# A fused cross-attention kernel: L0's softmax sums by products with ones, and products and MLP in smaller steps

## The chip, the cores and the metric

The kernel runs on one core of a Trainium2 chip. The metric is the device time of one execution in microseconds, the median of several executions. Lower is better.

## The reference

Sixteen independent units (the batch, `x` of 16 x 128 x 256 floats, `ctx` of the same shape) pass through four attention layers. What matters here is L0 and how its result goes on:

```python
# L0 (stage a and the first part of stage b); h = concat(ctx, x)
q  = x @ q_w + q_b;  k, v = h @ kv_w + kv_b          # 16 heads of 16 features, 256 keys
attn = softmax(mask(q k^T / 16))
attn_out = (attn @ v) @ out_w + out_b + x
out = rmsnorm(attn_out) * postnorm_w
out = gelu(out @ mlp_w1 + b1) @ mlp_w2 + b2 + x      # 256 -> 1024 -> 256
# L1 (stages b, c): 32 heads over 8 KV heads on that result, layernorm
# L2, L3 (stage d): two small attentions with ctx
```

## The kernel before

All engines run hand-ordered programs. A unit passes through stages a (L0's attention), b (L0's output MLP and L1's projections), c (L1's attention) and d (L2 and L3). Four or so units are under way at once: while unit u is in stage a, unit u-1 is in b and c, and the one before in d. What each engine does next is decided by a table: `TURNS` gives each step a time on each engine, `STARTS` an offset for each unit, and `PLAN` sorts all steps of an engine by the sum. The numbers are only an order. A step's function waits on semaphores and issues its instructions, so an engine that has to wait holds up all that stands behind it.

PSUM is three rings of banks: three for stream a, three for stream b (which stage d shares), two for stream c. `places()` walks TensorE's plan and gives each product the next bank of its ring. `wait_bank` holds a product until the tile that had the bank last has been read.

Stage a of a unit, in order: `a_project` (0 for the queries, 1 for the keys); a split of both into three bf16 parts, which go through DRAM into another layout (`a_gather`); `a_scores` in eight steps, each followed by a maximum on VectorE (L952); the maxima are split (`a_split`), turned (`a_maxima`, L522) and sent by DMA into a row of the queries; `a_values`; `a_weights` in eight steps, each followed by an exponential on ScalarE (L797); `a_attend`, the products of weights and values (L543), 32 of them, each with 32 columns of output of which 16 are values, one is the sum of the weights and 15 are nothing; `a_turn` and `a_join`, which turn the result, divide by the sums and turn it back; `a_out` (`wo0`) and the norm `a_norm`.

Stage b: `b_norm` (L572, then n_t on ScalarE, L818), `b_up` in two steps of four tiles each with a gelu behind every tile (L825), `b_down` in two steps (L588), `b_turn` (L596), `b_project` and its split (`b_stack`). Stage c: `c_scores` in eight steps, each of four products (L620) with four masked maxima on VectorE (L1015); `c_maxima` (L627); `c_weights` in eight steps (L634, L1033, L843); `c_attend`; `c_turn`, `c_join`, `c_out`, `c_norm`.

In the trace one f32 product is two records, and one bf16 product one. L464 is the line of `dense`, a helper for products of two terms; the tile names tell what it makes.

## Time and profile before

| | |
|---|---|
| time, median of 3 | 730.95 us (730.93 to 731.47) |
| time of the profiled execution | 729.43 us |
| its span in the trace | 727.6 us |
| TensorE busy | 627.8 us, 86% |
| VectorE busy | 480.0 us, 66% |
| ScalarE busy | 395.5 us, 54% |
| GpSimd busy | 154.6 us, 21% |

The span is from the first to the last instruction; the profiled execution's own time is 1.8 us longer. After the first two units the trace repeats itself: one unit enters and one leaves every 40.2 us. This is called the period below.

### The profile page before, as it was taken

The page shows a single profiled execution, that of the slowest core. Times are in us where ns is not written, and L with a number is a line of the kernel's source. Part 1 is how long each engine was busy: PE and PEld are TensorE (multiplying, and loading weights), DVE is VectorE, ACT ScalarE, POOL GpSimd, SP SyncE. Part 2 cuts the span into 40 slices and gives each one's busy share as a digit, 9 for nine tenths or more (in the row PEclk, how much of TensorE's full clock was granted, in tenths as well). Part 3 has the DMA queues.
Part 4 walks back from the last instruction along what each step waited for, and adds up shares of the span by engine and source line. Part 5 has one row for each costly group of instructions (what it writes and reads, how often), then busy time and mean ns, then how long its engine had stood idle before and what let it go on. Part 6 is the DMA issues. An engine that isn't in the chain of part 4 may idle for free.

```text
span 727.6 us, 15301 instructions
## 1 busy us (share of the span) xinstructions
PE 627.8 (86%) x5200; PEld 467.2 (64%) x5200; DVE 480.0 (66%) x2185; ACT 395.5 (54%) x965; POOL 154.6 (21%) x213
## 2 busy tenths in 40 slices
PE   2497988999999999999998999999999989979586
PEld 2274756676676767677776767676776767657344
DVE  4313568586776767686867767676868677674653
ACT  2053463847464665748474646648484746556142
POOL 6012030312222221302222212213022222111000
PEclk8588899999999999999999999999999999999678
DMA  5906152433414161433335151524334341501100
GB/s 140 326 8 146 41 120 80 105 98 89 119 45 121 48 154 55 121 86 107 102 82 127 36 129 48 150 59 114 94 101 108 85 118 35 136 25 32 49 9 29
DMA packets 74077, 66.84 MB, mean 92 GB/s; under 512 B 38913, under 2 KB 65041, under 8 KB 71057
## 3 DMA queue, kind: packets, MB, share of 16 engines
q1 hardware_dynamic: 74000, 65.88, 34.9%
q8 instruction: 42, 0.69, 0.4%
q14 instruction: 35, 0.28, 0.1%
HBM read 49.14 MB, written 15.99 MB: 90 GB/s over the span
## 4 chain that ended last, share of the span: by engine, by line
PE 43%; DVE 34%; issue 8%; ACT 7%; DMA 4%; POOL 2%; SPq 0%; DVEq 0%; ACTq 0%; POOLq 0%
DVE m L952 10%; DVE masked L1015 8%; PE bank_b L588 8%; PE bank_a L464 8%; PE bank_b L464 7%; PE bank_c L644 4%; ACT L825 2%; DVE p L1033 2%; PE bank_a L543 2%; ACT up L825 2%; PE bank_c L634 2%; PE bank_c L620 2%; DVE m L1015 1%; POOL rs L1165 1%; DVE m L1080 1%
## 5 line engine op out<-in xcount | busy, mean ns | idle before, releaser
L1015 DVE CUSTOM_DVE_ANT_0 masked<-bank_c,m_l 128x128 f32<-128x128 f32 x512 | 112.7, 289 | 13.5 <-issue 13.5
L1033 DVE TENSOR_TENSOR p<-bank_c,m_s 128x512 f32<-128x512 f32 x128 | 86.3, 685 | 31.5 <-PE bank_c L634 30.8
L952 DVE TENSOR_REDUCE m<-bank_a 128x2 f32<-128x512 f32 x128 | 80.2, 681 | 17.7 <-PE bank_a L515 17.7
L797 ACT ACTIVATE p<-bank_a 128x512 f32<-128x512 f32 x128 | 65.5, 611 | 45.9 <-PE bank_a L532 45.6
L843 ACT ACTIVATE p<-p 128x512 f32<-128x512 f32 x128 | 75.7, 625 | 14.1 <-DVE p L1033 13.3
L588 PE MATMUL bank_b<-w_down,up 128*128 128x256 f32 x256 | 61.4, 383 | 3.0 <-ACT up L825 2.9
L515 PE MATMUL bank_a<-k0s,q0s 97*128 97x256 bf16 x256 | 43.3, 288 | 23.7 <-DMA k0s<-k0d 14.3
L464 PEld LDWEIGHTS bank_b<-n_t,w_up 128*128 128x128 f32 x512 | 61.1, 196 | 2.2 <-ACT n_t L818 1.1
L464 PE MATMUL bank_b<-n_t,w_up 128*128 128x128 f32 x512 | 62.4, 280 | 0.0
L620 PE MATMUL bank_c<-k1s,q1s 72*128 72x128 bf16 x512 | 50.1, 227 | 12.5 <-DVE m L1015 10.1
L588 PEld LDWEIGHTS bank_b<-w_down,up 128*128 128x128 f32 x256 | 47.3, 190 | 17.2 <-ACT up L825 8.8
L1145 POOL TENSOR_TENSOR q0f<-q0f,q0p 128x256 f32<-128x256 f32 x16 | 10.7, 668 | 201.1 <-ACT q0p L779 201.1
L515 PEld LDWEIGHTS bank_a<-k0s,q0s 97*128 97x128 bf16 x256 | 21.0, 99 | 50.4 <-issue 26.8
L620 PEld LDWEIGHTS bank_c<-k1s,q1s 72*128 72x128 bf16 x512 | 31.9, 100 | 32.0 <-DVE m L1015 19.9
L634 PE MATMUL bank_c<-q1s,k1s 75*128 75x512 bf16 x128 | 45.5, 396 | 4.6 <-DMA q1s<-m1t 3.0
L1015 DVE DVE_READ_ACCUMULATOR2_ANT m<- 128x1 f32 x512 | 44.0, 86 | 0.0
L532 PE MATMUL bank_a<-q0s,k0s 100*128 100x128 bf16 x512 | 42.3, 225 | 1.7 <-DMA q0s<-m0t 1.4
L1190 POOL TENSOR_TENSOR rs<-ve,power 128x1 f32<-128x1 f32 x16 | 11.5, 719 | 137.2 <-DVE ve L1061 137.2
L1145 POOL TENSOR_TENSOR q1f<-q1f,q1p 128x256 f32<-128x256 f32 x16 | 10.7, 671 | 134.6 <-ACT q1p L837 134.6
L888 ACT ACTIVATE p<-bank_b,m3s 128x128 f32<-128x128 f32 x16 | 5.9, 368 | 61.5 <-DVE m3s L1100 61.5
L825 ACT ACTIVATE up<-bank_b,cols 128x128 f32<-128x128 f32 x128 | 35.0, 383 | 3.6 <-PE bank_b L464 3.4
L464 PE MATMUL bank_a<-wv,h_t 128*128 128x256 f32 x128 | 36.3, 432 | 0.0
(164 smaller groups left out, 1298.3 us busy)
## 6 DMA issues: line engine op xcount, KB each, us to landing
q1s<-q1d SPq DMA_DIRECT2D x48, 192.0 KB
k0d<-k0p SPq DMA_DIRECT2D x16, 384.0 KB, 2.8
k0s<-k0d SPq DMA_DIRECT2D x16, 384.0 KB, 4.3
h_t<-in_both_t SPq DMA_DIRECT2D x16, 256.0 KB, 2.7
k0s<-k0d SPq DMA_DIRECT2D x16, 256.0 KB, 5.1
q0d<-q0p SPq DMA_DIRECT2D x16, 192.0 KB, 2.3
q0s<-q0d SPq DMA_DIRECT2D x16, 192.0 KB, 2.8
q1d<-q1p SPq DMA_DIRECT2D x16, 192.0 KB, 2.3
```

The costliest lines, as they stand in the source:

```text
L464: mm = pe.matmul(dst, lhs(t), rhs(t), start=(t == 0), stop=(t == KT - 1))
L515: mm = pe.matmul(tile("a", u, A_S + n)[:, (h % 2) * 2 * P:(h % 2 + 1) * 2 * P], q0s[0:S0 + 1, slot, h, :], k0s[0:S0 + 1, slot, h, :], star ...
L532: mm = pe.matmul(tile("a", u, k)[:, (h % 4) * P:(h % 4 + 1) * P], k0s[0:R0, slot, h, s * P:(s + 1) * P], q0s[0:R0, slot, h, :], start=True ...
L588: mm = pe.matmul(tile("b", u, B_DOWN)[:, 0:H], up[:, m, :], w_down[:, m, :], start=(m == 0), stop=(m == MT - 1))
L620: mm = pe.matmul(tile("c", u, C_S + n)[:, g * P:(g + 1) * P], q1s[0:S1, slot, n * G1 + g, :], k1s[0:S1, slot, n, :], start=True, stop=True)
L634: pe.matmul(tile("c", u, C_ST + n)[:, :], k1s[0:R1, slot, n, :], q1s[0:R1, slot, n * G1:(n + 1) * G1, :].rearrange("r g q -> r (g q)"), st ...
L797: act.activation(p0[:, s, 4 * g:4 * g + 4, :].rearrange("p h q -> p (h q)"), tile("a", u, k)[:, :], ACT.Exp, scale=1.0 / D0).then_inc(read ...
L825: ins = act.activation(up[:, m, :], tile("b", u, B_UP + n)[:, (m % 4) * P:(m % 4 + 1) * P], ACT.Gelu_apprx_tanh, bias=b_up[:, m:m + 1])
L843: act.activation(rows, rows, ACT.Exp).then_inc(s_exp1, 1)
L952: dve.tensor_reduce(m0[:, 2 * n:2 * n + 2], tile("a", u, A_S + n)[:, :].rearrange("p (h n) -> p h n", h=2), AX_X, ALU.max, negate=True).th ...
L1015: ins = dve.tensor_tensor_reduce(masked[:, PLACE["c", u, C_S + n] % BANKS["c"], g, :], tile("c", u, C_S + n)[:, g * P:(g + 1) * P], m_l[:, ...
L1033: dve.tensor_tensor(p1[:, n * G1:(n + 1) * G1, :], tile("c", u, C_ST + n)[:, :].rearrange("p (g s) -> p g s", g=G1), m_s[:, u % SLOTS, :]. ...
```

## The change

For L0, `a_attend` becomes four steps. Steps 0 and 2 multiply the weights with the values of heads 0 to 7 and 8 to 15, steps 1 and 3 with a pattern of ones, so that each partition of the result holds one feature and, in the other half of the bank, the same partition holds the sum of that feature's head. Two heads share 32 partitions: the even head's values stand in columns 0 to 15 and the odd head's in 16 to 31, with zeros beside them. There are 64 products instead of 32. VectorE then takes the reciprocal of 128x256 sums (it was 128x16) and multiplies, and what comes out is already in the layout that `a_out` needs: the two turns on TensorE (six transposes) and two copies on ScalarE are gone. The MLP's `b_up` and `b_down` become four steps of two tiles each, `c_attend` two. The table is new throughout: the numbers of all steps have changed.

```diff
-A_Q, A_K, A_V, A_S, A_M, A_ST, A_PV, A_OT, A_FT, A_OUT = 0, 1, 2, 3, 11, 12, 20, 21, 22, 23
-B_KV, B_NT, B_UP, B_DOWN, B_XT, B_Q, B_V = 0, 1, 2, 4, 5, 6, 7
+A_Q, A_K, A_V, A_S, A_M, A_ST, A_PV, A_OUT = 0, 1, 2, 3, 11, 12, 20, 21
+B_KV, B_NT, B_UP, B_DOWN, B_XT, B_Q, B_V = 0, 1, 2, 6, 7, 8, 9
...
-    ("a_attend", (), dict(pe=12437, act=12356)),
-    ("b_load", (), dict(sp=12609)),
-    ("a_turn", (), dict(pe=12775, dve=12928)),
-    ("a_join", (), dict(pe=13059, act=13496)),
+    ("a_attend", (0,), dict(pe=15967)),
+    ("a_attend", (1,), dict(pe=16163)),
+    ("a_attend", (2,), dict(pe=16353)),
+    ("a_attend", (3,), dict(pe=16673, dve=16718)),
...
-            def a_attend(u):
-                wait_read(pe, "a", u, A_ST + 7)
-                wait_read(pe, "a", u, A_V)
-                wait_bank(pe, "a", u, A_PV)
-                for g in range(4):
+            def a_attend(u, n):
+
+                rows, sums = n // 2, n % 2
+                wait_read(pe, "a", u, A_ST + 5 + 2 * rows)
+                if n == 0:
+                    wait_read(pe, "a", u, A_V)
+                    wait_bank(pe, "a", u, A_PV)
+                at = (KT * sums + rows) * P
+                for i in range(2):
                     for s in range(2):
                         for c in range(4):
-                            mm = pe.matmul(tile("a", u, A_PV)[32 * c:32 * c + 32, g * P:(g + 1) * P], v0[:, u % SLOTS, s, 4 * g + c, :],
-                                           p0[:, s, 4 * g + c, :], start=(s == 0), stop=(s == 1), tile_position=(0, 32 * c))
-                mm.then_inc(made["a"], 1)
...
+                            h = 8 * rows + 2 * c + i
+                            left = ones[:, i, :] if sums else v0[:, u % SLOTS, s, h, :]
+                            mm = pe.matmul(tile("a", u, A_PV)[32 * c:32 * c + 32, at:at + P], left, p0[:, s, h, :], start=(i + s == 0),
+                                           stop=(i + s == 2), tile_position=(0, 32 * c))
...
-                for m in range(4 * n, 4 * n + 4):
-                    mm = dense(tile("b", u, B_UP + n)[:, (m % 4) * P:(m % 4 + 1) * P], lambda t: w_up[:, t, m * P:(m + 1) * P], lambda t: n_t[:, t, :])
+                for m in range(2):
+                    mm = dense(tile("b", u, B_UP + n)[:, m * P:(m + 1) * P], lambda t: w_up[:, t, (2 * n + m) * P:(2 * n + m + 1) * P], lambda t: n_t[:, t, :])
                 mm.then_inc(made["b"], 1)
...
-                dve.reciprocal(rc0[:].unsqueeze(2), heads[:, :, D0:D0 + 1]).then_inc(s_rc0, 1)
+            def a_attend(u, n):
+                if n < 3:
+                    return
+                before_made(dve, "a", u, A_OUT)
+                dve.wait_ge(s_pv0, u + 1)
+                dve.reciprocal(rc0[:], tile("a", u, A_PV)[:, H:2 * H]).then_inc(s_rc0, 1)
                 dve.wait_ge(s_rc0, u + 1)
-                dve.tensor_tensor(o0[:].rearrange("p (h d) -> p h d", h=NH0), heads[:, :, 0:D0],
-                                  rc0[:].unsqueeze(2).broadcast_to([P, NH0, D0]), ALU.mult).then_inc(read_of("a", u, A_OT), 1)
+                dve.tensor_tensor(f0t[:].rearrange("p t q -> p (t q)"), tile("a", u, A_PV)[:, 0:H], rc0[:],
+                                  ALU.mult).then_inc(read_of("a", u, A_PV), 1)
```

Three places of the new order are shown. The first is on TensorE, from the last `c_scores` of one unit (bank_c<-k1s,q1s) to `a_out` (wo,f0t) of the next; p,v are L0's products with the values, h_t,wq and h_t,wk its projections, h_t,wkv `b_keys`, and ctx_d `d_context`. Before:

```order
L620 MATMUL bank_c<-k1s,q1s 128x128 x4
L464 MATMUL bank_b<-h_t,wkv 128x128 x2
L620 MATMUL bank_c<-k1s,q1s 128x128 x4
L543 MATMUL bank_a<-p,v 32x128 x32
L677 MATMUL bank_b<-ctx_d,wk 32x256 x2
L620 MATMUL bank_c<-k1s,q1s 128x128 x4
L696 MATMUL bank_b<-x,wq 32x128 x2
L551 MATMUL bank_a<-ident,o0t 128x128 x4
L464 MATMUL bank_a<-h_t,wq 128x128 x4
L558 MATMUL bank_a<-ident,o 128x128 x2
L627 MATMUL bank_c<-ident_bf,m1p 96x128
L464 MATMUL bank_a<-wo,f0t 128x256 x2
```

The same place in the changed kernel, where one step of p,v and one of `c_scores` stand ahead of the first row:

```order
L554 MATMUL bank_a<-p,ones 32x128 x16
L622 MATMUL bank_c<-k1s,q1s 128x128 x4
L554 MATMUL bank_a<-p,v 32x128 x16
L622 MATMUL bank_c<-k1s,q1s 128x128 x4
L554 MATMUL bank_a<-p,ones 32x128 x16
L469 MATMUL bank_a<-h_t,wq 128x128 x4
L469 MATMUL bank_b<-h_t,wkv 128x128 x2
L679 MATMUL bank_b<-ctx_d,wk 32x256 x2
L681 MATMUL bank_b<-wv,ctx_d 128x128 x2
L469 MATMUL bank_a<-wo,f0t 128x256 x2
L698 MATMUL bank_b<-x,wq 32x128 x2
L629 MATMUL bank_c<-ident_bf,m1p 96x128
```

The products with weights are now dealt out one quarter between each of the last `c_scores`, `b_keys` and both parts of `d_context` stand behind them, and `a_out` comes before the turn of c's maxima instead of behind it.

The second place is the MLP on TensorE, with `c_weights` (bank_c<-q1s,k1s) between its parts. The rows of `b_up` and `b_down` run together, so that one row here can hold two steps. Before:

```order
L634 MATMUL bank_c<-q1s,k1s 128x512
L705 MATMUL bank_b<-k,q 128x256 x2
L634 MATMUL bank_c<-q1s,k1s 128x512 x2
L464 MATMUL bank_b<-n_t,w_up 128x128 x8
L679 MATMUL bank_b<-wv,ctx_d 128x128 x2
L464 MATMUL bank_b<-n_t,w_up 128x128 x8
L634 MATMUL bank_c<-q1s,k1s 128x512 x2
L588 MATMUL bank_b<-w_down,up 128x256 x4
```

And in the changed kernel:

```order
L707 MATMUL bank_b<-k,q 128x256 x2
L636 MATMUL bank_c<-q1s,k1s 128x512 x2
L469 MATMUL bank_b<-n_t,w_up 128x128 x8
L636 MATMUL bank_c<-q1s,k1s 128x512
L469 MATMUL bank_b<-n_t,w_up 128x128 x8
L636 MATMUL bank_c<-q1s,k1s 128x512 x2
L588 MATMUL bank_b<-w_down,up 128x256 x4
L636 MATMUL bank_c<-q1s,k1s 128x512
```

The order of the work hardly differs, but four tiles of `b_up` now take four places of the ring of three banks, so that the fourth stands on the bank of the first.

The third place is VectorE behind the last masked maximum of stage c. Before:

```order
L968 RECIPROCAL rc<-bank_a 128x16
L970 TENSOR_TENSOR o<-bank_a,rc 128x256
L1022 TENSOR_SCALAR m<-m 128x32
L923 CAST m1p<-m 128x32
L925 TENSOR_TENSOR m1r<-m,m1p 128x32
L927 CAST m1p<-m1r 128x32
L929 TENSOR_TENSOR m1p<-m1r,m1p 128x32
L1029 COPY m1t<-bank_c 96x128
L976 TENSOR_TENSOR y<-bank_a,res 128x256
```

And in the changed kernel:

```order
L968 RECIPROCAL rc<-bank_a 128x256
L970 TENSOR_TENSOR f0t<-bank_a,rc 128x256
L932 TENSOR_SCALAR mask_b<-mask_i 1x128
L1022 TENSOR_SCALAR m<-m 128x32
L920 CAST m1p<-m 128x32
L922 TENSOR_TENSOR m1r<-m,m1p 128x32
L924 CAST m1p<-m1r 128x32
L926 TENSOR_TENSOR m1p<-m1r,m1p 128x32
L976 TENSOR_TENSOR y<-bank_a,res 128x256
L1029 COPY m1t<-bank_c 96x128
```

The reciprocal is sixteen times as wide, and c's maxima are split behind it as before. Elsewhere, the transposes of stage d's weights (`d_turn`) have gone from ahead of `c_attend` to behind the first `a_scores`; VectorE's sum in `d_attend` from between the maxima of `a_scores` to behind them; and TensorE's `d_x` and `d_text_scores` from ahead of `a_maxima` to between it and the first `c_scores`. For the first unit, `fuse` (16 products of weights, once in the kernel) has gone from behind `b_norm` to ahead of `a_out`.

## Rows read from the trace of the kernel before

**Rows 1.** The page: TensorE's busy time, share and instructions.

```profile
PE 627.8 (86%) x5200; PEld 467.2 (64%) x5200; DVE 480.0 (66%) x2185; ACT 395.5 (54%) x965; POOL 154.6 (21%) x213
```

**Rows 2.** Busy time by stretch: start-up, and one period.

```profile
25.00:60.00 35.00, 29.86 (x210) 22.34 (x209) 9.84 (x26) 12.57 (x32) 4.97 (x7) 0.74 0.47 158
...
484.70:524.90 40.20, 37.28 (x328) 28.17 (x325) 29.34 (x136) 24.56 (x60) 9.26 (x13) 1.00 0.37 95
```

**Rows 3.** Timeline of TensorE: start, length, instruction, count, idle before it.

```profile
357.03 0.61 PE L620 MATMUL bank_c<-k1s,q1s 72*128 72x128 bf16 x8
...
358.62 0.40 PE L620 MATMUL bank_c<-k1s,q1s 72*128 72x128 bf16 x4 [0.30 <-DVE m L1015]
358.85 0.61 PE L532 MATMUL bank_a<-q0s,k0s 100*128 100x128 bf16 x8
...
362.04 0.40 PE L620 MATMUL bank_c<-k1s,q1s 72*128 72x128 bf16 x4
362.36 1.96 PE L543 MATMUL bank_a<-p,v 128*32 128x128 f32 x64
364.13 0.60 PE L677 MATMUL bank_b<-ctx_d,wk 128*32 128x256 f32 x4
...
365.83 1.06 PE L464 MATMUL bank_a<-h_t,wq 128*128 128x128 f32 x8
...
367.77 0.26 PE L627 MATMUL bank_c<-ident_bf,m1p 128*96 128x128 bf16 x1 [0.47 <-DVE m1p L929]
```

**Rows 4.** Timeline of TensorE around an earlier unit's products with weights.

```profile
81.75 1.96 PE L543 MATMUL bank_a<-p,v 128*32 128x128 f32 x64
83.63 0.40 PE L620 MATMUL bank_c<-k1s,q1s 72*128 72x128 bf16 x4
```

**Rows 5.** Groups by form: busy time, mean ns; idle before them.

```profile
L968 DVE RECIPROCAL rc<-bank_a 128x16 f32<-128x16 f32 x16 | 4.1, 257 | 11.0 <-PE bank_a L551 10.9
L1039 DVE RECIPROCAL rc<-bank_c 128x32 f32<-128x32 f32 x16 | 5.6, 348 | 6.2 <-PE bank_c L653 6.2
L797 ACT ACTIVATE p<-bank_a 128x512 f32<-128x512 f32 x128 | 65.5, 611 | 45.9 <-PE bank_a L532 45.6
```

**Rows 6.** Timeline of all engines, from the keys' projection to the MLP.

```profile
368.82 1.99 PE L464 MATMUL bank_a<-h_t,wk 128*128 128x256 f32 x8
...
370.85 0.84 ACT L784 ACTIVATE k0f<-bank_a,cols 128x256 f32<-128x256 f32 x2 [0.71 <-PE bank_a L464]
...
371.39 0.44 PE L572 MATMUL bank_b<-ident,y0n 128*128 128x128 f32 x2 [0.37 <-DVE y0n L982]
...
372.29 0.64 ACT L818 ACTIVATE n_t<-bank_b,cols 128x128 f32<-128x128 f32 x2
...
374.77 0.63 ACT L843 ACTIVATE p<-p 128x512 f32<-128x512 f32 x1 [0.41 <-DVE p L1033]
...
375.42 1.28 ACT L825 ACT_TABLE_LOAD   x1
...
376.72 2.18 ACT L825 ACTIVATE up<-bank_b,cols 128x128 f32<-128x128 f32 x8
...
378.01 1.97 PE L588 MATMUL bank_b<-w_down,up 128*128 128x256 f32 x8 [0.21 <-ACT up L825]
```

**Rows 7.** The same timeline, on to the next unit's first c_scores.

```profile
382.54 0.44 PE L596 MATMUL bank_b<-ident,x 128*128 128x128 f32 x2 [0.40 <-DVE x L988]
...
386.57 0.29 DVE L919 CAST q1p<-q1f 128x256 bf16<-128x256 f32 x1 [2.26 <-POOL q1f L1145]
...
387.33 2.48 DVE L952 TENSOR_REDUCE m<-bank_a 128x2 f32<-128x512 f32 x4 [0.46 <-PE bank_a L515]
...
391.17 0.41 DVE L1094 TENSOR_TENSOR x<-bank_b,x 128x256 f32<-128x256 f32 x1
...
394.33 0.24 PE L522 MATMUL bank_a<-ident_bf,m0p 128*48 128x128 bf16 x1 [0.36 <-DVE m0p L929]
...
397.19 0.61 PE L620 MATMUL bank_c<-k1s,q1s 72*128 72x128 bf16 x8
```

More of the change, by code:

```diff
@@ new lines @@
+    ("a_attend", (0,), dict(pe=15967)),
+    ("a_attend", (1,), dict(pe=16163)),
+    ("a_attend", (2,), dict(pe=16353)),
+    ("a_attend", (3,), dict(pe=16673, dve=16718)),
+    ("fuse", (), dict(pe=16682, act=16682)),
+    ("b_load", (), dict(sp=16884)),
+    ("b_keys", (), dict(pe=17040, act=17363)),
+    ("a_out", (), dict(pe=17389, act=17395, dve=17124)),
+    ("a_norm", (), dict(dve=17714, pool=17468)),
+    ("b_norm", (), dict(pe=18547, act=18011)),
+    ("b_up", (0,), dict(pe=18863, act=19013)),
@@ new lines @@
+    ("d_context", (1,), dict(pe=37329, dve=37581)),
+    ("d_query", (), dict(pe=37558, act=37714)),
+    ("d_scores", (), dict(pe=38664, act=38357, dve=38709)),
+    ("d_scale", (), dict(dve=41480)),
+    ("d_turn", (), dict(pe=42307, act=42137)),
+    ("d_context_keys", (), dict(pe=42778, act=44094)),
+    ("d_attend", (), dict(pe=43195, dve=43420)),
+    ("d_x", (), dict(pe=44167, act=44526)),
+    ("d_context_values", (), dict(pe=44263, act=44779)),
+    ("d_text_scores", (), dict(pe=44898, act=46680, dve=44898)),
@@ L164 @@
     "c_weights": lambda n: ("c", [C_ST + n]),
[L165 removed]
+    "c_attend": lambda half: ("c", [C_PV] if half == 0 else []),
     "c_turn": lambda: ("c", [C_TR]),
```

260 lines of the change are left out of this document (118 added, 142 removed).

## The prediction, made before the changed kernel was run

> **What bounds the kernel now.** I read the page first: TensorE is busy 86% of the span, the others far less [rows 1]. Then the stretches: once the first two units are through, every stretch of 40.2 us looks the same, with TensorE busy 37.28 us of it at the full granted clock, VectorE 29.34 and ScalarE 24.56 [rows 2]. So of a period TensorE does nothing in 2.9 us, and no other engine is near its limit. Then the chain of waits, which changes engine every few hundred nanoseconds: TensorE waits for VectorE's maxima, for the norm, for a gelu. The kernel is bound by TensorE's work in a fixed order, plus the waits that this order leaves. I therefore time one period from first `c_scores` to first `c_scores`, 357.03 to 397.19, in five legs [rows 3, 6, 7]:
>
> 1. to the turn of c's maxima, 367.77: 10.74
> 2. to the first `b_down`, 378.01: 10.24
> 3. to VectorE's first maximum of `a_scores`, 387.33: 9.32
> 4. to the turn of a's maxima, 394.33: 7.00
> 5. to the next first `c_scores`, 397.19: 2.86
>
> That makes 40.16. Fourteen such periods stand between a start of some 115 us and an end of some 50.
>
> **TensorE's added work.** The 64 records of products with values take 362.36 to 364.13, 1.77 us at the start of the next product [rows 3]. The products with ones have the same form and count, so +1.77. Six transposes go; two records of f32 with 128 columns cost what they cost in the queries' projection, 8 records in about 1.0 us [rows 3], and the transposes have one record each: -0.7. The MLP's and stage c's products are the same ones. Net +1.1 a period.
>
> To this comes switching. Before, the column-tiled products stood in one piece; now four quarters lie between full-width `c_scores`. Four `c_scores` products take 0.23 us when bf16 work of full width follows (358.62 to 358.85) and 0.32 when the tiled ones follow (362.04 to 362.36), and 64 tiled records take 1.77 when tiled work follows and 1.88 when `c_scores` does (81.75 to 83.63) [rows 3, 4]. A tour in and out so costs up to 0.20 us. There are three more tours: between 0 and 0.6 us. I take half, 0.10 a tour, because each of the 0.1 us has one row behind it and part may hide in a wait for VectorE. The Trainium skill (TensorEngine Tiling (Array Packing), Key Properties) says that a change of tiling mode drains TensorE, which speaks against just this interleaving. The trace agrees as far as the 0.09 and 0.11 us above go, and by that rule every tour pays in full, which would make the period 0.3 longer than I take it.
>
> **Leg 1, walked in the new order.** First `c_scores` at 0. ScalarE's exponentials can start at about 0.65 (one `c_scores`, one `a_weights`, the way through) and follow at 0.51 (65.5 us over 128) [rows 5]; the first quarter needs the sixth, done at 3.8, so it starts at 3.9. Each quarter is 0.89, the `c_scores` behind it 0.23, the tour 0.10: the fourth starts at 7.56 and ends at 8.45. Then the queries' projection 1.0, `b_keys` 0.5, the two parts of `d_context` 0.55 and 0.5: TensorE is free for `a_out` at 11.0. (`b_keys` and the second part are each half a query projection; the first is the row at 364.13.)
>
> VectorE meanwhile: last `c_scores` at 7.3, its four maxima done at about 8.6, then the reciprocal of 128x256. No row has it. 16 columns take 257 ns and 32 take 348 [rows 5], so 5.7 ns a column and 1.62 us for 256. It can't be under 0.42, the mean of the multiplication beside it, and if 348 ns over 32 columns were all slope it would be 2.78. I take 1.62, as the two rows differ in width alone. With the multiplication f0t is ready at 10.65, ahead of TensorE. At 2.78 it is 0.8 late a period, 11 us in all; that is in the range.
>
> `a_out` 0.95, `d_query` 0.35 (the same form as half of 364.13): the turn of c's maxima at 12.35. Leg 1 grows from 10.74 to 12.35, but has taken in `a_out`, half of `d_context` and `d_query`'s later place.
>
> **Leg 2.** The keys' projection starts 0.1 behind the turn. Before, it started at 368.82, ScalarE took up the keys at 370.85 (2.03 later), n_t at 372.29 (1.44), the table load for gelu at 375.42 (3.13, of which 0.41 was a wait for VectorE), the gelus at 376.72 (1.30) [rows 6]. The ScalarE list between is the same, so without the wait the gelus start 7.5 behind the keys' projection. Before, `b_up` had only two tiles of the bank ring, and `b_down` waited for the first four gelus [rows 6]. Now the fourth `b_up` stands on the first one's bank and can't begin before two gelus, 0.6 us: 8.1. By its products alone (n_t's second half, three steps of 0.9, one `c_weights`) TensorE would be there some 1.1 us earlier. Then that step 0.9, two `c_weights` 0.45: `b_down` at 9.45, or 9.55 from the turn, against 10.24. But measured from `a_out`, which now stands ahead of it, it is 10.85 against 10.1.
>
> **Legs 3 to 5.** In leg 3 the turn of d's weights no longer stands ahead of `a_scores`, so the 0.46 us that VectorE's first maximum waited for TensorE go; what is late next is the cast of q1p in front of it, which ended at 386.86 and itself waits for GpSimd [rows 7]. `b_keep`'s two copies now stand ahead of VectorE's last sum of `c_weights`, which makes the exponentials, and behind them q1p, about 0.25 later: 9.1. In leg 4 VectorE is nearly continuous, and its sum for d (391.17, 0.33 to the next) goes behind the split: 6.67. In leg 5 the transposes of x and `d_text_scores` come in, 0.22 and 0.45: 3.55, which also covers the DMA of the maxima as before.
>
> **The sum.** 12.35 + 9.55 + 9.1 + 6.67 + 3.55 = 41.22, against 40.16: +1.06 a period, 14.8 for fourteen. As a check: +1.1 of work and 0.3 of tours are 1.4, so the new order gives back 0.35 of the 2.9 us of waits.
>
> Start: unit 0 is alone, at a granted clock of 0.74 [rows 2]. The extra products cost up to 2.7 us there, `fuse` hides the reciprocal, and the fourth `b_up` waits for its bank too: +2. End: the turn of d's weights behind `c_attend` gives 0.6 back, `d_context` and `d_context_values` ahead of what is waited for take about as much; last period -0.3. In all 14.8 + 2 - 0.3 = +16.5. 727.6 + 16.5 = 744.1 of span, 1.8 around it as before, and the profiled execution was 1.5 under the median: 747.4. I say **748**.
>
> **Nothing-edits.** ScalarE loses two copies (about 1 us a period) and VectorE gains 1.36 us: both have 10 us free. Loads of h_t, x and the mask move past the DMA of c's maxima on SyncE's queue, now behind it; they are used a stage later. If this cover went, `c_weights` would start late, and with it the gelus. The keys' way through DRAM starts 0.1 behind the turn of c's maxima instead of 1.05, and `a_scores` needs it only at 18 us: hidden.
>
> **The rivals.**
>
> *The waits are given back (faster), 0.29.* The 2.9 us of waits are more than the 1.4 us added. The shorter way from weights to `a_out` (no copy, turn, division, turn, copy), the smaller MLP steps and the cover moved to where VectorE is slow could take most of them. For: five waits in the rows are of 0.2 to 0.5 us each right where the order has changed [rows 3, 6, 7]. Against: my walk finds leg 2 bound by ScalarE and the bank. If idle falls to 1.0 us the period is 37.28 + 1.4 + 1.0 = 39.7, fourteen give -6.9, with the start about 726. It decides if idle falls under 1.5 us a period.
>
> *It evens out, 0.06.* Idle falls to 1.5: within 0.2% of 731.
>
> *Everything is paid in full (much slower), 0.12.* Tours at 0.20 and f0t 0.8 late, or a `b_down` that waits for all gelus: +0.3 and +0.6 a period on top of 1.06, 27 us in all, about 760.
>
> *My walk, 0.53*: 748, from 739 (no tours, two small waits less) to 755.
>
> **How the numbers follow.** 0.2% (1.5 us) is about what a measurement of this kernel can tell from no change. Faster 0.29, same 0.06, slower 0.65. For 8 in 10 I go from 723, which leaves out a tenth of the faster side, to 762. The likeliest case's own range is 739 to 755.
>
> **What would show it.** In the profile after: period 41.2; reciprocal of 1.6 us; `a_out` starting with no wait for VectorE, 11 us behind the first `c_scores`; TensorE waiting around a microsecond for the second gelu ahead of the last quarter of `b_up`; TensorE busy about 38.5 of a period. I am wrong if that wait is missing (ScalarE reached the gelus sooner) or if first `c_scores` follow each other at under 40.2; or, on the other side, if f0t comes late.

## The result: slower by 3.3%

The changed kernel takes 754.94 us (median of four, 754.65 to 755.42); the kernel before took 730.94 beside it (730.61 to 731.47). The ratio is 1.0328, with a 95% interval from 1.0310 to 1.0346. I had forecast 748 with a range of 723 to 762 and gave "slower" 0.65. It came out in my likeliest case, the walk, and near that case's upper edge of 755. Ratios leave out executions that took over 1.5% longer than the fastest one of the same kernel, which touches a single one, in the last run below.

The page of the changed kernel, its engine rows (PE is TensorE's matrix products, PEld its weight loads, DVE VectorE, ACT ScalarE, POOL GpSimd):

```profile
span 752.8 us, 17139 instructions
PE 654.8 (87%) x6128; PEld 484.8 (64%) x6128; DVE 510.3 (68%) x2186; ACT 381.5 (51%) x933; POOL 155.5 (21%) x213
```

Against [rows 1], TensorE has 928 more records and is busy 27.0 us longer; the span grew by 25.2. VectorE has 30 us more, ScalarE 14 less. Of VectorE's 30, 24 are the wider reciprocal and 6 the scaling of y0n, which is looked at below.

Busy time in the five legs of one period after the change, from first `c_scores` to first `c_scores` (columns: length, then busy time and count of PE, weight loads, DVE, ACT, POOL, then TensorE's granted clock, DMA share, GB/s):

```profile
371.43:384.48 13.05, 12.53 (x222) 9.69 (x220) 11.30 (x84) 6.34 (x17) 0.00 (x0) 1.00 0.11 31
384.48:394.15 9.67, 8.46 (x55) 6.58 (x54) 5.39 (x16) 8.05 (x23) 4.24 (x5) 1.00 0.31 94
394.15:402.96 8.81, 8.52 (x54) 5.68 (x53) 5.67 (x15) 6.96 (x15) 1.62 (x3) 1.00 0.66 165
402.96:409.52 6.56, 5.74 (x40) 4.26 (x37) 6.32 (x16) 1.49 (x4) 2.04 (x3) 1.00 0.57 130
409.52:413.05 3.53, 3.53 (x20) 3.09 (x20) 2.69 (x9) 0.63 (x2) 1.41 (x2) 1.00 0.29 57
sum 41.62, PE 38.77 PEld 29.30 DVE 31.37 ACT 23.46 POOL 9.32; mean PE 7.75 PEld 5.86 DVE 6.27 ACT 4.69 POOL 1.86
```

This period is 41.62 us where the one of the prediction was 40.16. The same view over twelve whole periods, from the third unit's first `c_scores` to the fifteenth's, before and after:

```profile
156.16:637.86 481.70, 445.32 (x3889) 338.95 (x3888) 352.46 (x1633) 293.90 (x722) 110.88 (x157) 1.00 0.37 95
163.31:663.01 499.70, 464.79 (x4586) 351.60 (x4584) 375.60 (x1632) 282.25 (x697) 111.76 (x156) 1.00 0.35 91
```

A period is 41.64 us where it was 40.14. TensorE works 38.73 of it where it worked 37.11, so work grew by 1.62, and it idles 2.91 where it idled 3.03. (The 2.9 of [rows 2] come from a stretch cut at other points.) Of the waits only 0.12 us a period was given back. The clock is at its full level throughout.

TensorE's timeline in leg 1 and around the MLP (start, length, instruction, count, idle before it):

```profile
373.13 0.40 PE L622 MATMUL bank_c<-k1s,q1s 72*128 72x128 bf16 x4 [0.41 <-DVE m L1015]
...
375.16 0.39 PE L622 MATMUL bank_c<-k1s,q1s 72*128 72x128 bf16 x4
375.51 1.08 PE L554 MATMUL bank_a<-p,v 128*32 128x128 f32 x32
376.52 0.40 PE L622 MATMUL bank_c<-k1s,q1s 72*128 72x128 bf16 x4
376.85 1.08 PE L554 MATMUL bank_a<-p,ones 128*32 128x128 f32 x32
...
379.53 1.08 PE L554 MATMUL bank_a<-p,ones 128*32 128x128 f32 x32
380.54 1.16 PE L469 MATMUL bank_a<-h_t,wq 128*128 128x128 f32 x8
...
383.18 1.03 PE L469 MATMUL bank_a<-wo,f0t 128*128 128x256 f32 x4
...
392.72 1.16 PE L469 MATMUL bank_b<-n_t,w_up 128*128 128x128 f32 x8 [0.81 <-ACT up L819]
...
394.15 1.89 PE L588 MATMUL bank_b<-w_down,up 128*128 128x256 f32 x8
...
408.25 1.13 PE L469 MATMUL bank_c<-wo,f1t 128*128 128x256 f32 x4 [0.47 <-ACT f1t L847]
```

Read the starts. A product quarter and the `c_scores` behind it take 1.34 us (375.51, 376.85), of which the quarter is 1.01 and the `c_scores` 0.33. The turn of c's maxima (384.48) and the turn of a's no longer wait; before they waited 0.47 and 0.36 [rows 3, 7]. A new wait of 0.81 stands ahead of the last quarter of `b_up`.

VectorE's reciprocal and scaling in the same leg:

```profile
380.75 1.76 DVE L968 RECIPROCAL rc<-bank_a 128x256 f32<-128x256 f32 x1 [0.17 <-PE bank_a L554]
382.54 0.42 DVE L970 TENSOR_TENSOR f0t<-bank_a,rc 128x256 f32<-128x256 f32 x1
```

f0t is there at 382.96, 0.2 us before TensorE comes to `a_out`. That small slack matters below.

### The profile page after: what moved, and what is told of

It reads as the page before. It is cut to its first block, busy times and chain, and to the rows that moved or that the text cites. A ratio compares the mean times of both kernels' runs of the same rounds, so it can differ in the third digit from the quotient of the medians.

```text
span 752.8 us, 17139 instructions
## 1 busy us (share of the span) xinstructions
PE 654.8 (87%) x6128; PEld 484.8 (64%) x6128; DVE 510.3 (68%) x2186; ACT 381.5 (51%) x933; POOL 155.5 (21%) x213
## 4 chain that ended last, share of the span: by engine, by line
PE 53%; DVE 19%; ACT 12%; issue 6%; DMA 6%; POOL 2%; SPq 1%; DVEq 0%; ACTq 0%; POOLq 0%
PE bank_a L469 11%; DVE m L950 10%; PE bank_b L469 9%; PE bank_a L554 9%; PE bank_b L588 7%; PE bank_c L622 3%; PE bank_c L636 2%; DVE masked L1015 2%; ACT p L799 2%; PE bank_a L537 2%; ACT p L871 2%; ACT k0f L786 2%; DMA k0s<-k0d 1%; PE bank_b L681 1%; POOL q1f L1145 1%
## 5 line engine op out<-in xcount | busy, mean ns | idle before, releaser
L950 DVE TENSOR_REDUCE m<-bank_a 128x2 f32<-128x512 f32 x128 | 79.2, 682 | 12.6 <-PE bank_a L520 12.6
L469 PE MATMUL bank_b<-n_t,w_up 128*128 128x128 f32 x512 | 68.5, 284 | 12.2 <-ACT up L819 11.2
L469 PEld LDWEIGHTS bank_b<-n_t,w_up 128*128 128x128 f32 x512 | 63.4, 195 | 21.5 <-ACT up L819 13.9
L520 PE MATMUL bank_a<-k0s,q0s 97*128 97x256 bf16 x256 | 45.1, 291 | 22.1 <-DMA k0s<-k0d 18.0
L1165 POOL TENSOR_TENSOR rs<-ms,power 128x1 f32<-128x1 f32 x16 | 8.8, 548 | 261.5 <-DVE ms L980 261.5
L781 ACT ACTIVATE q0f<-bank_a,cols 128x128 f32<-128x128 f32 x32 | 10.0, 363 | 73.7 <-PE bank_a L469 73.7
L819 ACT ACTIVATE up<-bank_b,cols 128x128 f32<-128x128 f32 x128 | 36.8, 371 | 5.5 <-PE bank_b L469 5.3
L537 PEld LDWEIGHTS bank_a<-q0s,k0s 100*128 100x128 bf16 x512 | 31.7, 100 | 9.7 <-ACT p L799 6.8
```

The lines of the kernel that those rows point to most:

```text
L469: mm = pe.matmul(dst, lhs(t), rhs(t), start=(t == 0), stop=(t == KT - 1))
L520: mm = pe.matmul(tile("a", u, A_S + n)[:, (h % 2) * 2 * P:(h % 2 + 1) * 2 * P], q0s[0:S0 + 1, slot, h, :], k0s[0:S0 + 1, slot, h, :], star ...
L537: mm = pe.matmul(tile("a", u, k)[:, (h % 4) * P:(h % 4 + 1) * P], k0s[0:R0, slot, h, s * P:(s + 1) * P], q0s[0:R0, slot, h, :], start=True ...
L950: dve.tensor_reduce(m0[:, 2 * n:2 * n + 2], tile("a", u, A_S + n)[:, :].rearrange("p (h n) -> p h n", h=2), AX_X, ALU.max, negate=True).th ...
```

## Experiments

Every ratio is to the kernel before, run on the same chip. None of the twelve is faster than it.

### The changed kernel with the MLP back in halves

```
-    ("b_up", (1,), dict(pe=19035, act=19050)),
-    ("b_up", (2,), dict(pe=19635, act=19650)),
-    ("b_up", (3,), dict(pe=19833, act=19878)),
+    ("b_up", (1,), dict(pe=19635, act=19050)),
...
-    ("b_down", (1,), dict(pe=20310)),
-    ("b_down", (2,), dict(pe=20355)),
-    ("b_down", (3,), dict(pe=20383)),
+    ("b_down", (1,), dict(pe=20355)),
```

> The changed kernel with the MLP back in two steps of four tiles (ones, scaling and the changed table stay; the two up steps stand where the table has the first and third quarter, the two down steps where it has the first and third). My theory: the small steps cost something in the changed kernel too, because the last quarter of b_up waits 0.81 us for the gelus to free its bank; with two steps that wait goes, b_down's first four products wait for four gelus instead of two, which the table's distance from 19.6 to 20.3 covers in part. Leg 2 (turn of c's maxima to first b_down) falls by 0.4 to 0.9 us a period, the kernel by 6 to 13 us, to 742 to 749 us. Rival 1: the quarters are what keeps PE fed: with halves b_down waits for gelus longer than the 0.81 that goes, 755 to 770 us. Rival 2: PE is nearly full in this leg and nothing moves, 755 us within 1.

Measured: 754.41 us (750.67 to 754.78), ratio 1.0312 (1.0284 to 1.0340). The profiled execution took 750.67; the other three took 754.2 to 754.8, so the rows are those of a better execution than the median. Even there the period is 41.01 us in some units and 41.5 in most. The bank wait is gone and leg 2 is 8.99 instead of 9.67, as expected. Where half a microsecond is lost again is shown by TensorE's wait for VectorE's sum of the MLP in two neighbouring units of this run:

```profile
396.03 0.44 PE L594 MATMUL bank_b<-ident,x 128*128 128x128 f32 x2 [0.29 <-DVE x L984]
...
437.54 0.44 PE L594 MATMUL bank_b<-ident,x 128*128 128x128 f32 x2 [0.79 <-DVE x L984]
```

The starts of the units follow each other at 10,000 steps of the table, give or take some 25. With c's sixth weights at 30356 and the second half of `b_down` at 20355, they change places from unit to unit. Where the weights come second, VectorE's p of that step stands ahead of the sum in its queue:

```profile
436.46 0.69 DVE L1029 TENSOR_TENSOR p<-bank_c,m_s 128x512 f32<-128x512 f32 x1 [3.06 <-PE bank_c L632]
437.07 0.41 DVE L984 TENSOR_TENSOR x<-bank_b,res_b 128x256 f32<-128x256 f32 x1
```

So quarters cost the changed kernel 0.7 us a period in leg 2, and in most units my table for the halves lost most of it again. My figure (6 to 13 us) was missed in the total, which is what the second rival says, nothing moves; the mechanism my figure rests on was there, and the uneven order hid it.

### The kernel before with the MLP in quarters

```
-    ("b_up", (1,), dict(pe=15428, act=15423)),
+    ("b_up", (1,), dict(pe=15381, act=15381)),
+    ("b_up", (2,), dict(pe=15428, act=15423)),
+    ("b_up", (3,), dict(pe=15429, act=15424)),
```

> The kernel before with the MLP in four steps of two tiles alone, each pair of steps where the step of four tiles stood. My theory: bank b has two slots, so the third step of b_up waits for the first two gelus and the fourth for four; these waits are bare, since nothing stands between the steps: +0.6 to +1.5 us a period, 740 to 752 us. Rival: small steps hand tiles over sooner and the first gelu starts half a step sooner, so b_down starts sooner: 722 to 730 us. No effect: 731 us within 1.5.

Measured: 757.03 us (755.93 to 759.21), ratio 1.0363 (1.0340 to 1.0385): more than I allowed. TensorE's last two quarters of `b_up` in one unit of this run:

```profile
388.48 2.05 PE L469 MATMUL bank_b<-n_t,w_up 128*128 128x128 f32 x16 [1.81 <-ACT up L832]
```

The third quarter waits 1.81 us for the gelus in this unit; a unit later it is the fourth that waits, 1.36. Where the third waits, the second part of `d_context` stands ahead of it and has taken a place of the ring of three banks. Leg 2 is 13.0 us in such units and 11.0 to 11.8 in the others, where it was 10.1 to 10.6. With no more than that one step between them, quarters hold TensorE longer than halves.

### Ones alone, in the order of before

```
-    ("a_attend", (), dict(pe=12437, act=12356)),
-    ("a_turn", (), dict(pe=12775, dve=12928)),
-    ("a_join", (), dict(pe=13059, act=13496)),
+    ("a_attend", (0,), dict(pe=12437)),
+    ("a_attend", (1,), dict(pe=12438)),
+    ("a_attend", (2,), dict(pe=12439)),
+    ("a_attend", (3,), dict(pe=12440, dve=12928)),
```

> The ones and the scaling in partitions alone: the MLP in two steps, and the table of the kernel before, with the four steps of a's products in one piece where they stood, and the reciprocal where the turn's reciprocal stood. My theory: the products of ones and values stand in one run of 64, so only one tour in and out of column tiling is paid, but the reciprocal of 1.76 us and the multiplication are then waited for by a_out with little between, where before ScalarE's copy, the turn, the reciprocal of 32 columns and the join stood: a_out comes 1 to 2.5 us later than before and the MLP behind it. 745 to 775 us, 762 the likeliest. Rival 1: what is added costs PE only the extra products less the turns (about +0.9 us a period by the 32 more tiled matmuls against the six turns that go), and the latency is covered by c's and b's steps: 744 to 747 us. Rival 2: it is faster than before (under 729 us), and the changed table is what costs.

Measured: 805.4 us (803.52 to 807.09), ratio 1.1021 (1.0993 to 1.1050). It is the largest miss, 30 us above the end of my range. Leg 1 is 14.10 us instead of 10.74. TensorE's rows there:

```profile
398.84 1.08 PE L550 MATMUL bank_a<-p,v 128*32 128x128 f32 x32
399.74 1.06 PE L550 MATMUL bank_a<-p,ones 128*32 128x128 f32 x32
400.61 1.06 PE L550 MATMUL bank_a<-p,v 128*32 128x128 f32 x32
401.49 1.06 PE L550 MATMUL bank_a<-p,ones 128*32 128x128 f32 x32
402.36 0.60 PE L675 MATMUL bank_b<-ctx_d,wk 128*32 128x256 f32 x4
402.89 0.40 PE L618 MATMUL bank_c<-k1s,q1s 72*128 72x128 bf16 x4
...
407.62 0.26 PE L625 MATMUL bank_c<-ident_bf,m1p 128*96 128x128 bf16 x1 [2.90 <-DVE m1p L922]
```

The last `c_scores` stands behind the whole piece. VectorE idles 2.78 us ahead of the last maxima, then does them, then the reciprocal and the multiplication, and only then c's maxima, for which TensorE waits 2.90 us. So the ones don't only need products; in the old order they lie on a chain TensorE, VectorE, TensorE.

That isn't all of the miss. Leg 2 grew too, from 10.24 to 11.45, with the old steps in it. This is the stretch of the keys' projection in it, with TensorE's granted clock third from the end:

```profile
408.66:411.69 3.03, 3.03 (x10) 2.27 (x9) 1.34 (x6) 0.51 (x2) 0.55 (x1) 0.57 0.05 11
```

The projection takes 3.03 us where it took 1.83 before (368.82 to 370.65), at a granted clock of 0.57: behind its wait of 2.90 TensorE has the lower of its two levels, 1.2 GHz, for most of the stretch. Such a drop stands in every period of this run. The kernel before and the changed kernel have none between 125 and 650 us. At about 1.2 us a period this is an estimated 17 of the 74 us.

The rows of leg 1 also give the price of a quarter inside a piece: 0.90, 0.87, 0.88 and 0.87 us.

### The order of stage d alone

```
-    ("d_turn", (), dict(pe=37184, act=38015)),
+    ("d_turn", (), dict(pe=38230, act=38015)),
-    ("d_attend", (), dict(pe=38968, dve=38968)),
-    ("d_x", (), dict(pe=39342, act=39506)),
-    ("d_text_scores", (), dict(pe=39621, act=39637, dve=39895)),
+    ("d_attend", (), dict(pe=38968, dve=39560)),
+    ("d_x", (), dict(pe=40360, act=39506)),
+    ("d_text_scores", (), dict(pe=40470, act=41740, dve=40480)),
```

> The kernel before with only stage d's middle steps moved to where the changed table has them between a's scores and a's weights (the turn behind the first a_scores, attend, turn of x and text scores later; on VectorE and ScalarE the same). My theory: the changed table's order of these steps is what shortens legs 3 and 4 (first b_down to turn of a's maxima: 16.32 us before, 15.37 after) and lengthens leg 5 (2.86 to 3.53): alone it gives 0 to -0.4 us a period, 725 to 731 us. Rival 1: it gives the whole -0.9 without leg 5's cost: 717 to 722 us. Rival 2: these steps only work with the other moves of the table and wait for each other here: 733 to 745 us.

Measured: 738.8 us (736.86 to 738.92), ratio 1.0103 (1.0085 to 1.0122). Legs 3 and 4 fall from 16.32 to 15.71 and leg 5 grows from 2.86 to 3.65, so the best periods are 40.2 to 40.4. In others leg 1 is 0.7 us longer or more. The shortening of legs 3 and 4 is no gain, as the same steps come back in leg 5. The time is the second rival's.

### The changed order alone, twice

The kernel before (turn and join kept, no ones, MLP in halves) with the changed table. What had no place in that table I placed myself, first so, then later:

```
+    ("a_attend", (), dict(pe=15967, act=16000)),
+    ("a_turn", (), dict(pe=16353, dve=16400)),
+    ("a_join", (), dict(pe=16900, act=16950)),
...
-    ("a_attend", (), dict(pe=15967, act=16000)),
-    ("a_turn", (), dict(pe=16353, dve=16400)),
-    ("a_join", (), dict(pe=16900, act=16950)),
+    ("a_attend", (), dict(pe=16125, act=16125)),
+    ("a_turn", (), dict(pe=16800, dve=16820)),
+    ("a_join", (), dict(pe=17150, act=17200)),
```

> The kernel before (no ones, turn and join kept, MLP in two steps) in the changed table: every step stands where the table of the MLP-in-two-steps run has it; a's products stand in one piece where the first quarter stood, the turn behind c's seventh scores, the join behind a's first projection, and the second b_down step always behind c's sixth weights. My theory (the changed order is good by itself, the ones and their tours are what cost): legs 2 to 5 stay as in that run, 27.97 us (8.99, 8.40, 7.05, 3.53), and leg 1 is 13.05 less the four quarters of 1.01 and 0.3 of slower c_scores, plus one piece of products of 1.77, the turn 0.49 and the join 0.28: 11.25 us. Period 39.2 us, total about 723 us (715 to 729). Rival 1: the changed table only pays because the quarters fill the waits of c's scores; VectorE's maxima then bind leg 1 and the join is waited for: leg 1 of 12 us or more, 731 to 745 us. Rival 2: the table costs by itself as moving stage d alone did: above 745 us.

> As the run of the table alone (no ones, turn and join kept, MLP in two steps, changed table), with a's products behind c's sixth scores, the turn behind a's first projection and the join behind the first context step, where more of PE's own work covers ScalarE's copy and VectorE's division. In the run before it PE waited 0.84 us for the last exponentials, 0.17 for the copy and 0.23 for the division in leg 1 of 13.04 us. My theory: these waits were my places and not the table's; leg 1 falls to 11.8 us, the period to 39.9, the kernel to 743 to 750 us. Rival 1: the waits move to VectorE's maxima and to the join: leg 1 stays at 12.6 us or more, 757 us or more. Rival 2: the table without the ones gets below the kernel before: under 729 us.

Measured: 762.79 us (762.14 to 765.08), ratio 1.0441 (1.0416 to 1.0466), and 749.54 us (747.52 to 751.2), ratio 1.0244 (1.0223 to 1.0266). TensorE's waits in leg 1 of the first:

```profile
380.52 1.95 PE L543 MATMUL bank_a<-p,v 128*32 128x128 f32 x64 [0.84 <-ACT p L797]
...
383.19 0.66 PE L551 MATMUL bank_a<-ident,o0t 128*128 128x128 f32 x4 [0.17 <-ACT o0t L802]
...
385.41 0.41 PE L558 MATMUL bank_a<-ident,o 128*128 128x128 f32 x2 [0.23 <-DVE o L970]
```

Leg 1 is 13.04 us there, just what the ones make it: turn, join and the waits for exponentials, copy and division take as long as the products with ones and their tours. My hope of 11.25 was wrong. Placed later, the best units reach 12.26 and a period of 40.38; others stay near 13.3, with 0.84 us of wait for exponentials and 0.81 for a maximum. So the changed order, without any ones, is slower than the kernel before in both of my placements. A better one isn't excluded.

Not all of this is the period. The first `c_scores` comes at 85.81 us in the first of the two and at 82.37 in the second, against 76.16 before, so 9.7 and 6.2 us are lost at the start. In the first, two periods of 42.8 us instead of 41.15 also hold a stretch at the lower clock (granted 0.96 over the whole period).

### No products with ones

This kernel leaves out the sums and takes the reciprocal of the products with the values, so it computes something else.

```
-                for i in range(2):
+                for i in range(0 if sums else 2):
...
-                dve.reciprocal(rc0[:], tile("a", u, A_PV)[:, H:2 * H]).then_inc(s_rc0, 1)
+                dve.reciprocal(rc0[:], tile("a", u, A_PV)[:, 0:H]).then_inc(s_rc0, 1)
```

> The changed kernel without the products of ones (leaves out the sums: the reciprocal of 256 columns is taken of the products with the values instead, and all steps, the order and the scaling stay). My theory: two quarters of 1.01 us and two tours go from PE: leg 1 falls by 2.2 us (two of 1.01, 0.2 of two slower c_scores), to 10.9 us if nothing else binds; the reciprocal comes up to one quarter earlier, and a_out still waits little. Period 39.5 us, total 722 to 727 us. Rival 1: VectorE binds as soon as PE's work goes (its maxima, the reciprocal of 1.76 us and the multiplication lie one behind the other): leg 1 of 11.8 to 12.6 us, 736 to 750 us. Rival 2: PE's products were hidden, nothing moves: 755 us.

Measured: 735.79 us (732.96 to 739.65), ratio 1.0072 (1.0045 to 1.0098); 19 us under the changed kernel. The period is 40.3 to 40.45 and leg 1 11.89, where I had 10.9: this is the first rival's leg (11.8 to 12.6), and the time lies 0.2 us below its range. What stops it, on TensorE and on VectorE:

```profile
371.21 1.13 PE L469 MATMUL bank_a<-wo,f0t 128*128 128x256 f32 x4 [0.56 <-DVE f0t L970]
```

```profile
368.95 0.08 DVE L1015 DVE_READ_ACCUMULATOR2_ANT m<- 128x1 f32 x1
368.95 1.75 DVE L968 RECIPROCAL rc<-bank_a 128x256 f32<-128x256 f32 x1
370.73 0.42 DVE L970 TENSOR_TENSOR f0t<-bank_a,rc 128x256 f32<-128x256 f32 x1
```

TensorE now waits 0.56 us for f0t. The reciprocal starts the moment VectorE has read out c's last maximum, with no gap: VectorE binds. The products with ones had hidden it. So 2.2 us of TensorE's time gave 1.2.

### Two tours instead of four

```
-    ("a_attend", (0,), dict(pe=15967)),
+    ("a_attend", (0,), dict(pe=16162)),
-    ("a_attend", (2,), dict(pe=16353)),
+    ("a_attend", (2,), dict(pe=16672)),
```

> The changed kernel with the four product steps in two pairs (values and ones of one half one behind the other, then a run of c's scores, then the other pair), so that PE goes into column tiling twice a period instead of four times; the same products. My theory: a tour costs about 0.22 us (a quarter's 32 tiled records take 1.01 us to the next c_scores where half of the 64 of before is 0.885, and the c_scores in front takes 0.33 instead of 0.23), so leg 1 falls from 13.05 to 12.6 us and the kernel by 6.5 us, to 748 to 749 us. Rival 1: the quarters' 0.12 us more than half of 1.77 is the reading of ones, not the tour: 0.2 us a period, 752 us. Rival 2: the c_scores that now follow each other wait for VectorE's maxima and give it all back or more: 755 to 765 us.

Measured: 751.56 us (750.7 to 752.26), ratio 1.0281 (1.0266 to 1.0296), period 41.41, leg 1 12.84. That is 0.2 us a period where I expected 0.44. TensorE's rows:

```profile
372.90 0.92 PE L622 MATMUL bank_c<-k1s,q1s 72*128 72x128 bf16 x8
373.75 1.08 PE L554 MATMUL bank_a<-p,v 128*32 128x128 f32 x32
374.65 1.06 PE L554 MATMUL bank_a<-p,ones 128*32 128x128 f32 x32
375.64 0.62 PE L622 MATMUL bank_c<-k1s,q1s 72*128 72x128 bf16 x8
376.19 1.08 PE L554 MATMUL bank_a<-p,v 128*32 128x128 f32 x32
```

A pair takes 1.89 us against 2.02 for two quarters apart, and eight `c_scores` records without a wait take 0.55 (375.64 to 376.19) against 0.66: 0.24 us a tour, both ends. But the first eight take 0.85, so 0.30 of the 0.5 saved is a wait between them. So the second rival took part of the gain, not all. The first rival has the right total, 752, but not the reason: it puts the quarters' 0.12 us down to reading the ones, and a quarter of values apart takes the same 1.01.

### Pairs, halves and a steady order together; and with a narrow reciprocal

```
-    ("a_attend", (1,), dict(pe=16163)),
+    ("a_attend", (1,), dict(pe=15969)),
-    ("a_attend", (3,), dict(pe=16673, dve=16718)),
+    ("a_attend", (3,), dict(pe=16355, dve=16718)),
-    ("b_down", (1,), dict(pe=20355)),
+    ("b_down", (1,), dict(pe=20395)),
```

and, on top of it:

```
-                dve.reciprocal(rc0[:], tile("a", u, A_PV)[:, H:2 * H]).then_inc(s_rc0, 1)
+                dve.reciprocal(rc0[:, 0:16], tile("a", u, A_PV)[:, H:H + 16]).then_inc(s_rc0, 1)
```

> The changed kernel with three things together: the MLP in two steps, the second b_down step always behind c's sixth weights, and the product steps in two pairs that stand one c_scores earlier than in the run of the pairs (behind c's fifth and behind its seventh scores), so that c's scores don't follow each other before the first pair. From the runs: halves -0.69 us a period where the order is right (41.62 to 40.93 to 41.01), pairs -0.46 where c's scores don't wait. My theory: they add up: period 40.5 us, 737 to 741 us. Rival 1: the second run of two c_scores waits for VectorE again, period 40.75, 741 to 744 us. Rival 2: with PE's work gone the reciprocal binds a_out and the gain stops at 744 to 750 us.

> The run with pairs and halves together, with a reciprocal of 16 columns instead of 256, repeated over the features by the multiplication (leaves out the division by each feature's own sum: most rows are scaled by a wrong sum). That run was expected at 737 to 741 us and took 756.5; in it a_out waited 0.57 us for VectorE's f0t, leg 1 13.36 us. My theory: PE's saved work was turned into this wait; VectorE reaches the reciprocal only behind c's last maxima, and 1.76 us and the multiplication lie bare behind that. With 0.26 us instead of 1.76 the wait goes, leg 1 falls by 0.57 us to 12.8 us, c's maxima, which stand behind the reciprocal on VectorE, don't bind, and the period is 40.6 to 40.8 us: 742 to 747 us. Rival 1: most of that run's loss lies in other legs (its periods spread from 41.3 to 42.0) and stays: 749 to 754 us. Rival 2: with VectorE 1.5 us freer, waits for it elsewhere in the period go too: under 740 us.

The pairs here stand one `c_scores` earlier than in the run before, so this isn't the plain sum of the two gains. In the second kernel the multiplication repeats 16 reciprocals over all columns; it leaves out the division by each feature's own sum.

Measured: 756.5 us (755.24 to 757.56), ratio 1.0340 (1.0320 to 1.0361), and 742.25 us (741.2 to 742.75), ratio 1.0151 (1.0127 to 1.0174). The two gains did not add up; leg 1 became longer than in the changed kernel, 13.35. Groups of VectorE's reciprocal and TensorE's `a_out` in the first of the two, then in the second (busy us, mean ns, idle before them):

```profile
L964 DVE RECIPROCAL rc<-bank_a 128x256 f32<-128x256 f32 x16 | 28.1, 1754 | 9.9 <-PE bank_a L550 9.9
L465 PE MATMUL bank_a<-wo,f0t 128*128 128x256 f32 x64 | 18.0, 403 | 10.6 <-DVE f0t L966 10.6
```

```profile
L964 DVE RECIPROCAL rc<-bank_a 128x16 f32<-128x16 f32 x16 | 4.0, 253 | 10.1 <-PE bank_a L550 10.1
L465 PE MATMUL bank_a<-wo,f0t 128*128 128x256 f32 x64 | 16.7, 383 | 0.3 <-DVE f0t L966 0.3
```

In the first, c's last scores come behind the second pair, so VectorE comes to the reciprocal 9.68 us into the leg instead of 9.32, right behind its last maximum, while TensorE is free for `a_out` sooner: it waits 10.6 us in all. With 16 columns that wait is 0.3, leg 1 is 12.53, the best periods 40.5, and 14 us go. So in this order the wide reciprocal is on the path. In the changed kernel `a_out` shows no wait for f0t in the steady periods, with 0.2 us to spare: there TensorE's slower quarters hide it. No run narrows the reciprocal in the changed kernel itself.

### GpSimd's order

```
-    ("a_project", (0,), dict(pe=6784, act=6784, dve=6784, pool=7753)),
+    ("a_project", (0,), dict(pe=6784, act=6784, dve=6784, pool=7440)),
```

> The changed kernel with GpSimd's correction q0f put back ahead of rs, as in the kernel before. My theory: VectorE's y0n takes 726 ns instead of 353 because q0f now runs on GpSimd at the same time; with the old order y0n is back at 353 ns in all periods, the normalised rows are there 0.37 us sooner, and since the first up products then wait for n_t on ScalarE, which works at k0p until 388.00, the time moves by less than 1 us (754 to 755). Rival 1: y0n takes 726 ns for another reason and stays so. Rival 2: the 0.39 us wait of PE for y0n was on the path: period -0.3 us, 750 us.

Measured: 754.58 us (754.36 to 754.81), ratio 1.0323 (1.0302 to 1.0343). In the changed kernel GpSimd's q0f starts at 386.15 and takes 0.67 us, over VectorE's y0n at 386.21; here it runs earlier. VectorE's y0n in the changed kernel, then in this one:

```profile
L982 DVE TENSOR_SCALAR y0n<-y,rs 128x256 f32<-128x256 f32 x16 | 11.6, 726 | 10.6 <-POOL rs L1165 10.6
```

```profile
L982 DVE TENSOR_SCALAR y0n<-y,rs 128x256 f32<-128x256 f32 x16 | 5.6, 353 | 10.6 <-POOL rs L1165 10.6
```

The duration follows GpSimd's order; the time doesn't change.

### Filling two waits of the kernel before

```
-    ("b_keep", (), dict(pe=14240, dve=14130)),
+    ("b_keep", (), dict(pe=16420, dve=16510)),
-    ("d_scores", (), dict(pe=34601, act=34653, dve=34669)),
+    ("d_scores", (), dict(pe=34240, act=34653, dve=34669)),
```

> The kernel before with two steps of its table moved into waits: stage d's first scores (0.84 us of PE) ahead of the turn of y0n, where PE waited 0.37 us, and the turn of b's keys and values from ahead of it to ahead of the turn of x (which waited 0.40 us for VectorE's sum). My theory: 0.37 and 0.25 us of waits are filled: -0.4 to -0.6 us a period, 721 to 725 us. Rival 1: the turn of y0n comes 0.5 us later, n_t with it, and the first up products wait for it: no gain or slower, 730 to 738 us. Rival 2: only one of the two waits is filled, 725 to 728 us.

Measured: 752.47 us over six executions (749.64 to 754.3 and one of 763.62), ratio 1.0273 (1.0248 to 1.0298). TensorE from the turn of y0n to the MLP:

```profile
381.48 0.41 PE L572 MATMUL bank_b<-ident,y0n 128*128 128x128 f32 x2 [0.45 <-DVE p3t L1108]
...
384.10 3.31 PE L464 MATMUL bank_b<-n_t,w_up 128*128 128x128 f32 x16 [0.82 <-ACT p L875]
```

d's scores took slots of bank b sooner, but ScalarE reads them where it did. The first `b_up` waits 0.82 us for that reading, and just ahead of it TensorE waits 0.57 for VectorE's p. Together they are about what leg 2 grows by in most units. A step moved on one engine alone holds its bank until the others come to it.

The 3.31 us of the 16 records, which took 1.95 before, are another matter. The stretch, with the granted clock third from the end:

```profile
384.10:387.40 3.30, 3.30 (x17) 3.30 (x18) 2.73 (x7) 0.94 (x3) 2.01 (x3) 0.57 0.45 123
```

The granted clock is 0.57, most of the stretch at the lower level, behind waits of 0.45, 0.57 and 0.82 us. In four periods leg 2 is 12.6 to 13.0 us; in the others, but for the first, it is 11.3 to 11.8, and the period 41.2 to 41.7. So waits cost twice here: their own length, and in some units the clock behind them. My rivals had neither price.

## Why the prediction was right, and where it missed

**The bound and the period.** A fixed order on TensorE plus its waits: right. The period came to 41.62 against 41.22, with work up by 1.62 (I had 1.4) and 0.12 of the waits given back (I had 0.35). The 0.40 between the two periods is a difference: leg 1 was 0.70 too short in my sum and leg 2 0.12, and legs 3 to 5 were 0.42 too long. That they offset each other was luck.

**Added products and tours: the mis-sized term.** Leg 1 was 12.35 in my sum and is 13.05. The first quarter starts at 4.08, not 3.9. From there to the queries' projection I had 4.55 and it took 5.03; the rest (2.64 and 1.30) I had within 0.1. The mis-sized step is "There are three more tours" and "I take half, 0.10 a tour". A quarter apart takes 1.01 where one in a piece takes 0.87 to 0.90, and the `c_scores` ahead 0.33 where it is 0.23 without one: 0.22 to 0.24 us a tour. And there are four more tours, not three: before, `d_context`'s tiled products (ctx_d,wk) stood directly behind p,v and shared their tour, and now they stand alone. The price is the full one of my own rows [rows 3, 4]. It hangs on the tiling and not on what is multiplied: quarters of values and of ones take the same 1.01, also where full-width f32 follows (379.53 to 380.54), and a `c_scores` ahead of full-width f32 took 0.24 in the kernel before (361.18 to 361.42). The Trainium skill (TensorEngine Tiling (Array Packing), Key Properties) says that changing the tiling mode drains TensorE. The trace agrees: all four quarters paid, at 0.22 to 0.24 us, and my discount was wrong. The pairs show it by experiment, though a wait took 0.3 of what they saved.

**Reciprocal.** 1.62 forecast, 1.76 measured, f0t at 11.53 of the leg instead of 10.65, `a_out` without a wait as forecast. My reason was too comfortable: I saw 0.35 us of slack, and it is 0.2. The run without ones and the narrow reciprocal show what lies behind it: take enough of TensorE's work away and VectorE binds.

**Leg 2.** 9.55 forecast, 9.67 measured; the wait for the second gelu, "around a microsecond", is 0.81. Both single runs of the MLP agree on the mechanism: the bank of the later quarters waits for gelus. Halves would have been better by 0.7 us a period in this place.

**Legs 3 to 5.** 8.81, 6.56 and 3.53 against 9.1, 6.67 and 3.55. Leg 3 was 0.3 better than I walked it. What legs 3 and 4 save, leg 5 pays for, as my sum had it; in the run of stage d alone the same shortening came with a like loss in leg 5 (2.86 to 3.65), and with a longer leg 1 in some units.

**Start and end.** The first `c_scores` comes at 80.00 us, where it was at 76.16:

```profile
80.00 0.39 PE L622 MATMUL bank_c<-k1s,q1s 72*128 72x128 bf16 x4
```

That is +3.8, of which 2.7 is there by the first `a_scores` (27.22 instead of 24.57), before any product of the change. The trace names a moved step. ScalarE at the start of the changed kernel:

```profile
12.25 0.31 ACT L766 ACTIVATE ident_bf<-ident 128x128 bf16<-128x128 f32 x1 [3.10 <-DMA b_down<-in_b_down]
12.59 0.84 ACT L786 ACTIVATE k0f<-bank_a,cols 128x256 f32<-128x256 f32 x2
```

In the new table ScalarE's `start`, a copy that waits for a load, stands ahead of the keys' k0f. Before, it stood behind, and k0f started at 10.26. My prediction didn't list this move. Not all of the delay is its doing: the unit's keys' projection took 3.62 us here and 2.47 before, and it took 3.62 in the run of stage d alone too, where these steps stand as before. In the first run of the changed order alone it took 2.46, and k0f still started at 13.07. No run puts `start` back.

The span adds up: fifteen periods from the first unit's first `c_scores` to the last unit's are +21.9, the start +3.8 and the end -0.6, which is +25.2. My sum of +16.5 counted otherwise, fourteen periods and a start that runs to the second unit's first `c_scores`. That one came 5.45 later (121.16 against 115.71), where I had 2, and fourteen periods were +20.3, where I had 14.8. So I was 8.7 us low in the span: 5.5 for the periods and 3.4 for the start, less 0.3 for the end. The time missed by only 7, because the median lay 0.3 above the profiled execution where I had added 1.5, and because I rounded 747.4 up to 748. Neither had a reason in the kernel.

**The rivals.** "The waits are given back" needed idle under 1.5 us a period; it is 2.9. Of TensorE's old waits three went (0.47, 0.36, 0.21), one came (0.81 for gelus), and one grew (for f1t, from 0.26 to 0.47). Those for c's maxima hardly moved: 0.30 and 0.23 before, 0.41 after. "Everything in full" had the tours right; the late f0t and the wait for all gelus stayed away.

**What stays open.** The parts don't add up to the whole: quarters alone in the old order cost 26 us, ones alone in it 74, the new order alone 18 to 32, all together 24. So "what the ones cost" has no single number; in the changed order their products cost 19. No table was found that brings ones below the kernel before. `c_attend` in two steps was not tried alone; its products still stand in one piece of 1.92 us, as before.
